# Both 512-query halves of a value product issued together in the key-major attention pass

**Trace summary.** How to read it: one execution, slowest core, us unless ns; L and a number is a source line. 1 busy time by engine, 2 the same in 40 slices (tenths; PEclk the granted TensorE clock), 3 DMA queues, 4 the chain that set the end, 5 groups by cost and what they waited for, 6 DMA issues and landing times.

```text
span 2463.4 us, 25529 instructions
## 1 busy us (share of the span) xinstructions
PE 2183.1 (89%) x8768; PEld 1279.7 (52%) x8768; DVE 1270.8 (52%) x1714; ACT 1404.9 (57%) x1979; POOL 464.5 (19%) x331
## 2 busy tenths in 40 slices
PE   7787878788999999997999999897999999995999
PEld 4433333336465555635555464644646464653777
DVE  4616254567354453746627273758717263566334
ACT  3657575756656474764747475664757566464211
POOL 1000000023030402115030121204112030402542
PEclk9897988889999999998999999998999999997999
DMA  8311202124130303146130301334221030413111
GB/s 243 97 33 34 69 1 70 40 73 102 36 99 6 98 1 88 57 117 150 53 82 19 86 18 42 102 106 134 44 54 46 11 93 5 137 47 88 52 45 40
DMA packets 60081, 167.33 MB, mean 68 GB/s; under 512 B 8392, under 2 KB 10952, under 8 KB 55120
## 3 DMA queue, kind: packets, MB, share of 16 engines
q1 hardware_dynamic: 59984, 166.08, 25.0%
HBM read 99.97 MB, written 14.70 MB: 47 GB/s over the span
## 4 chain that ended last, share of the span: by engine, by line
PE 59%; issue 13%; DVE 11%; ACT 9%; POOL 4%; DMA 3%; SPq 1%; ACTq 0%; DVEq 0%; POOLq 0%
PE tail L1020 12%; PE pair L1189 9%; PE tail L1164 9%; PE tail L985 6%; PE pair L1069 6%; PE pair L1144 5%; ACT pair L632 4%; DVE neg_max L867 4%; PE pair L1046 4%; PE pair L985 4%; ACT probs L643 3%; PE tail L1013 2%; DVE x_next L751 2%; POOL u_lo L478 2%; DMA w_proj<-in_wproj 1%
## 5 line engine op out<-in xcount | busy, mean ns | idle before, releaser
L643 ACT ACTIVATE probs<-pair 128x1024 f32<-128x1024 f32 x512 | 499.8, 1025 | 266.6 <-PE pair L1189 263.5
L867 DVE TENSOR_REDUCE neg_max<-pair 128x1 f32<-128x1024 f32 x512 | 598.6, 1217 | 72.4 <-PE pair L1144 69.8
L632 ACT ACTIVATE pair<-pair,neg_max 128x1024 f32<-128x1024 f32 x512 | 557.4, 1089 | 76.6 <-DVE neg_max L867 74.5
L1144 PE MATMUL pair<-k_st,q_st 97*128 97x512 f32 x1024 | 397.2, 484 | 80.8 <-ACT pair L632 60.4
L470 POOL TENSOR_TENSOR w_lo<-w_raw,w_hi 128x512 fp32r<-128x512 f32 x112 | 148.1, 1354 | 1238.0 <-DVE fc_bias L780 1234.4
L1189 PE MATMUL pair<-q_st,k_st 99*128 99x512 f32 x1024 | 346.5, 451 | 31.9 <-DMA q_st<-stat_t 14.1
L1144 PEld LDWEIGHTS pair<-k_st,q_st 97*128 97x128 f32 x1024 | 189.9, 206 | 263.1 <-ACT pair L632 197.4
L1189 PEld LDWEIGHTS pair<-q_st,k_st 99*128 99x128 f32 x1024 | 176.1, 193 | 276.2 <-ACT probs L643 147.6
L1164 PE MATMUL tail<-probs,v_tok 128*32 128x512 f32 x2048 | 269.6, 604 | 11.7 <-ACT probs L643 11.7
L1069 PE MATMUL pair<-h,w_qkv 128*128 128x512 f32 x512 | 225.4, 598 | 2.8 <-issue 2.8
L786 DVE CAST u_hi<-u_full 128x512 fp32r<-128x512 f32 x128 | 100.3, 803 | 234.8 <-ACT u_full L563 214.4
(11 more groups left out here) (111 smaller groups left out, 2431.8 us busy)
## 6 DMA issues: line engine op xcount, KB each, us to landing
w_raw<-in_wfc SPq DMA_DIRECT2D x16, 1026.0 KB, 4.9
x_next<-in_x SPq DMA_DIRECT2D x8, 2048.0 KB, 8.4
q_st<-q_hi SPq DMA_DIRECT2D x128, 128.0 KB, 4.7
k_st<-k_hi SPq DMA_DIRECT2D x128, 128.0 KB, 2.9
w_raw<-in_wfc SPq DMA_DIRECT2D x16, 1024.0 KB, 5.5
w_qkv<-in_wqkv SPq DMA_DIRECT2D x17, 769.5 KB, 4.5
attn_acc<-in_proj_b SPq DMA_DIRECT2D x4, 2048.0 KB, 15.2
mlp_acc<-in_fc_b SPq DMA_DIRECT2D x4, 2048.0 KB, 22.5
```

What stands on the lines that cost most here:

```text
L632: nc.scalar.activation(pair[t % 3][:, :], pair[t % 3][:, :], ACT.Exp, bias=neg_max[:, t:t + 1], accum_out=den[:, t:t + 1]).then_inc(exp_do ...
L643: nc.scalar.activation(probs[:, (kt % 2) * HG + h, :], place(units, "score", t)[:, :], ACT.Exp).then_inc(exp_done, 1)
L867: nc.vector.tensor_reduce(neg_max[:, t:t + 1], pair[t % 3][:, :], AX_X, ALU.max, negate=True).then_inc(neg_max_ready, 1)
L1144: last = nc.tensor.matmul(pair[t % 3][:, half * N:(half + 1) * N], q_st[0:MAX_ROW, h, qt * P:(qt + 1) * P], k_st[0:MAX_ROW, h, half * N:(h ...
```

**Starting point.**

| | before |
|---|---|
| time, median of 3 runs | 2466.57 us (2464.44 to 2471.5) |
| span of the profiled execution | 2463.4 us |
| TensorE matmul busy | 2183.1 us (89%) |
| TensorE weight load busy | 1279.7 us (52%) |
| ScalarE busy | 1404.9 us (57%) |
| VectorE busy | 1270.8 us (52%) |
| GpSimd busy | 464.5 us (19%) |
| mean granted TensorE clock | 0.947 |
| value products (L1164), x2048 | 269.6 us busy |
| key-major scores (L1189), x1024 | 346.5 us busy |
| second-pass exponentials (L643), x512 | 499.8 us busy, 266.6 us idle before them |

**Computes.**

```python
qkv = x @ qkv_w.T + qkv_b
q, k, v = ...                                   # 16 heads of 32
attn = jnp.einsum('bhnd,bhmd->bhnm', q, k) * scale
attn = jnp.where(mask[:, None, :, :], attn, -1000000000.0)
attn = jax.nn.softmax(attn, axis=-1)
out = jnp.einsum('bhnm,bhmd->bhnd', attn, v)
return out.transpose(0, 2, 1, 3).reshape(b, n, cdim) @ proj_w.T + proj_b
```

**Patch.** The two halves of a value product, which stood behind the second and the fourth head's score of the next key tile, are both issued behind the third head's score. The waits, counts and buffers stay as they are.

```diff
-WEIGH_AFTER = (1, 3)
+WEIGH_AFTER = 2
...
-                def weigh(kt, half):
-
-                    if half == 0:
-                        pe.wait_ge(exp_done, 2 * TILES * n + TILES + HG * (kt + 1))
-                    for h in range(HG):
-                        last = nc.tensor.matmul(tail[h * HD:(h + 1) * HD, half * N:(half + 1) * N],
-                                                v_tok[:, kt, h * HD:(h + 1) * HD],
-                                                probs[:, (kt % 2) * HG + h, half * N:(half + 1) * N],
-                                                start=kt == 0, stop=kt == TT - 1)
-                    last.then_inc(probs_used, 1)
+                def weigh(kt):
+
+                    pe.wait_ge(exp_done, 2 * TILES * n + TILES + HG * (kt + 1))
+                    for half in range(HALVES):
+                        for h in range(HG):
+                            last = nc.tensor.matmul(tail[h * HD:(h + 1) * HD, half * N:(half + 1) * N],
+                                                    v_tok[:, kt, h * HD:(h + 1) * HD],
+                                                    probs[:, (kt % 2) * HG + h, half * N:(half + 1) * N],
+                                                    start=kt == 0, stop=kt == TT - 1)
+                        last.then_inc(probs_used, 1)
...
-                        if h in WEIGH_AFTER and kt:
-                            weigh(kt - 1, WEIGH_AFTER.index(h))
+                        if h == WEIGH_AFTER and kt:
+                            weigh(kt - 1)
...
-                for half in range(HALVES):
-                    weigh(TT - 1, half)
+                weigh(TT - 1)
```

**Effect.** New time over old: 1.0036, so close to no change.

| | before | after |
|---|---|---|
| time, median of 11 runs each | 2468.65 us | 2477.84 us (2470.72 to 2487.39) |
| ratio after / before | | 1.0036, 95% interval 1.0022 to 1.005 |
| span of the profiled execution | 2463.4 us | 2476.6 us |
| mean granted TensorE clock | 0.947 | 0.945 |

The kernel became slower by 0.36% (8.9 us by the ratio). The time lies outside the predicted range, on the side given 14 in 100. The page after gives the groups of the second pass: busy us, mean ns of one | idle before, releaser.

What follows compares the result with a forecast made beforehand. It took TensorE as the limit where projections are mixed in, and a loop through the score buffers elsewhere. 4 x 0.4 - 12 x 0.3 gave about -2 us, hence 2465 us, between 2456 and 2474 us.

Steps and rivals of the forecast that it cites:

- the side given 14 in 100: Whole kernel: slower by over 0.3%, chance 0.14; within 0.3% had 0.72, faster by over 0.3% had 0.14.
- the sum of what the new order costs: Second pass, all 16 steps: 4 x 0.4 us lost less 12 x 0.3 us gained, about -2 us.
- The loop exists and is about 4.25 us, so plain key tiles gain and lose nothing.: Key tiles without projections: 0.04 + 0.5 + 1.92 + 0.77 + 1.02 = 4.25 us replaces 4.22 to 4.24 us, saving nil.
- The prediction's rival: That loop takes 4.4 us a round: 48 rounds cost 7 us more, about 2475 us; slower by over 0.3%: 0.14.
- About 0.4 us lost at the start and end of a pass at the head of a batch.: Four steps without projections: the fourth exponential comes later at start and end of each pass, about 0.4 us lost.
- About 0.25 us gained in each key tile with a projection.: Four key tiles in each of 12 steps: TensorE stays the limit, 0.25 us x 48 = 12 us gained.
- The end of the pass is unchanged.: End of each second pass: still 1.92 us behind the last exponential, as before the change.

**Why the prediction was wrong.**

It gave 2465 us, no measurable change; the kernel takes 2477.84 us against 2468.65 us. The step that failed is the sum of what the new order costs: 0.4 us lost in each of the four passes at the head of a batch and 0.3 us gained in each of the 12 others, -2 us in all. The passes show 1.17 us lost and 0.06 us gained, about +4 us. Of the 12.8 us between forecast and result these mis-sized terms are about 6 us (an estimate from the tile times); 2.1 us are the starting point (2466.57 us from 3 runs, 2468.65 us from 11), and nearly 5 us stay open. The main cause that the runs show is a new chain of waits that the value products, issued together, make in the second pass. In a key tile without a projection, the third score waits for the last exponential of the tile before, both value halves follow, then the fourth score and its exponential: 0.04 + 0.73 + 1.85 + 0.68 + 0.02 + 1.03 = 4.37 us, where TensorE alone had set 4.24 us. In the key tile with the spread unit (two further matmuls in the same three buffers, whose result VectorE copies) the fourth exponential follows 5.04 us behind the one before, in place of 4.18 us. With one half of the two put behind the fourth score instead, plain key tiles take 4.24 us again (that kernel took 2471.13 us, ratio 1.0017, 1.0 to 1.0034). The four passes at the head of a batch have no projections, whose key tiles gain from the new order, to make up for it, and take 34.99 in place of 33.82 us; with the changed order in those four alone the kernel is 0.22% slower (+5.4 us, interval 1.7 to 9.4), with it in the 12 others alone it is unchanged (0.9997, 0.9977 to 1.0016).

Point by point:

- *The loop exists and is about 4.25 us, so plain key tiles gain and lose nothing.* Mechanism right, size wrong. The prediction put 0.5 us for the third score from its start to that of the value product, close to the 0.47 us of a score that follows a projection without a wait; behind its wait the score took 0.73 us. Two other terms were each about 0.07 us too long (value halves 1.92 for 1.85 us, fourth score with its semaphore 0.77 for 0.70 us) and hid part of that. The loop takes 4.37 us, and 0.13 us over 44 such key tiles is 5.7 us. The prediction's rival, 4.4 us per round and about 2475 us, had the length of the loop right; that its time was near too is in part luck, since the tile times give 4 us in all and not 8.
- *About 0.4 us lost at the start and end of a pass at the head of a batch.* Mis-sized: the pass lost 1.17 us, of which 0.54 us (9.41 against 8.87 us) in key tiles 1 and 2 and 0.13 us in each of the five behind them. The prediction had not put the spread unit (0.67 us on the chain) and VectorE's copy of it (1.24 us) into the loop.
- *About 0.25 us gained in each key tile with a projection.* Right in direction, too small: from 5.97 to between 5.61 and 5.64 us. Two scores in a row behind the projection cost 0.92 us, and both halves cost 1.85 us; the 1.92 us that the prediction took is from the end of the pass. But this holds in three key tiles of a pass, the first gains only 0.16 us, and 0.86 us of key tile 1 and 2 x 0.13 us behind the last projection go against it: 3 x 0.34 + 0.16 - 0.86 - 0.26 = 0.06 us per pass. The forecast was 0.3 us. Kept to the key tiles with projections, the change gave what was hoped for: 39.64 in place of 40.73 us per pass, 2460.77 us in all, 0.3% faster.
- *The end of the pass is unchanged.* Right: 1.92 us behind the last exponential before and after.
- *The granted clock* was not in the sum. In the profiled execution after the change it fell to 1.2 GHz in key tile 1 in five passes of the later batches, 1.6 us each, and before the change in none of the 12 passes of the later batches. This is 8 of the 13.2 us between those two executions, but not shown to be the change's doing: kernels with the old order in that place had such falls as well, 4.6 us for one in a pass at the head of a batch, and over all runs with a recorded clock the kernel before has a mean of 0.945 (62 runs) and the changed one of 0.946 (19 runs). A comparison of two single executions could have blamed the wrong thing.

What stays open: the order accounts for about 4 us by the tile times, while the timings say 8.9 us (interval 5.4 to 12.3) and, measured again, 6.7 us (1.7 to 11.6). The second agrees with the tile times, the first leaves 1 us or more. In two further kernels the first scores of each pass were issued twice, to fill TensorE's gaps there, one with the old order and one with the changed one. No fall was left in the later passes, their passes differ by about 1 us, and the changed order was still 8.6 us behind (2483.8 against 2475.2 us). Nearly all of the difference between their two profiled executions lies outside the passes (8.9 us), in stretches whose instructions are the same, and the record there has 22 us more at 1.2 GHz. A difference of that size also comes without the order: over the eleven profiles the time outside the passes runs from 1835.5 to 1848.8 us and that at 1.2 GHz in it from 231 to 258 us, and two executions of the changed kernel took 1840.0 and 1844.9 us. So single profiles can't tell whether the order makes the rest of the loss by way of the clock elsewhere; nor do the mean clocks of all runs show it.

**What to carry to other kernels.**

Fewer switches between two kinds of matmul pay where TensorE is saturated by other work: kept to the key tiles with projections, this change is a gain of 0.3% (ratio 0.997). Where TensorE is only just ahead of the engine it feeds, write down the loop through the buffers: the unit that waits, everything issued behind it, the unit that feeds the other engine, and that engine's time. Take the duration of the waiting unit from one that was read after a wait, not in a stream. A pass that took 4.24 us per tile on TensorE with 3.98 us of ScalarE work had only 0.26 us of room, and 1.85 us in one piece ahead of the score that ScalarE waited for used it up. And where the loss is 0.3%, measure the parts apart: with the changed order in the 4 passes without projections alone, and in the 12 others alone, the loss was found in the first; two single profiles of the changed kernel alone differ by 5.2 us (2476.6 and 2481.8 us).

**What the runs showed of the hardware.**

- The same two matmuls of a score hold up what comes behind them by 0.73 to 0.74 us when they begin after a wait, 0.66 to 0.67 us behind a value product, and 0.46 us behind another score (0.92 us for two units).
- The clock record of each profile changes only at evenly spaced times. Take the place of a pass's first exponential between two of them as a fraction. In the nine profiles of kernels that issue each score once, with 108 passes in the later batches, all 19 passes that began at 0.76 to 0.91 had a fall in key tile 1, and of the 89 others one had (at 0.53). These bounds were read from the same passes, and none of them was tested on new ones. In the two profiles of kernels that issue the first scores twice, and so have no gaps there, two passes began at 0.85 and 0.87 and had none. Without the doubled scores TensorE stands idle for 0.18 to 0.27 us ahead of each score at the start of the pass. That these gaps matter for the fall rests on these two passes alone. By the Trainium skill ("TensorE: Matmul & The Clock Gate", section "What's actually happening"), the monitor behind the clock counts in a free-running rhythm that "doesn't reset when your kernel starts". The traces agree: in the eleven profiles the program's first instruction lay at fractions from 0.09 to 0.98.
- Falls differ in cost with the order under them. In passes with both halves together a fall cost 1.5 to 1.6 us; in one of them, in the changed kernel, the granted clock was 0.59 over the 4 us from 773.90 us on. Where the halves are issued apart, it cost 3.7 to 4.7 us; in one such pass, in the kernel with the halves together only in key tiles with projections, the clock was 0.50 over the 10.2 us from 1223.1 us on, and the pass took 38.45 in place of 33.82 us. So the cost goes with how long the clock stays low.
